# A turn table for attention on all engines, and a scaling step moved from VectorE to ScalarE

**Profiler page.** The page is one execution under the profiler, slowest core; times in us unless marked ns, Lnnn a source line. Parts: engine busy times, 40 slices in busy tenths (PEclk is TensorE's granted clock), DMA queues, the critical chain, the costliest instruction groups (busy, mean ns, idle before and its releaser), DMA issues.

```text
span 527.1 us, 12474 instructions
## 1 busy us (share of the span) xinstructions
PE 400.2 (76%) x3581; PEld 258.9 (49%) x3582; DVE 341.1 (65%) x885; ACT 273.6 (52%) x524; POOL 207.8 (39%) x368
## 2 busy tenths in 40 slices
PE   0553695977768496664839369999999999999996
PEld 0422342443424253331414145678777777777775
DVE  8075666788959777895764374546566555656575
ACT  0334576575738567472554232356655655565630
POOL 3430103213451806344242371025555555555560
PEclk9996598777969788795777788999999999999999
DMA  7977545263555537364464349436888888874487
GB/s 219 343 185 218 182 145 188 83 197 133 191 165 167 205 117 240 133 191 155 134 209 155 132 146 323 143 113 191 260 262 257 258 264 263 265 217 138 130 339 299
DMA packets 76737, 104.81 MB, mean 199 GB/s; under 512 B 12630, under 2 KB 57782, under 8 KB 76694
## 3 DMA queue, kind: packets, MB, share of 16 engines
q1 hardware_dynamic: 56886, 70.57, 43.2%
q10 hardware_dynamic: 13712, 15.47, 9.9%
q0 software_dynamic: 6096, 18.23, 9.3%
HBM read 57.33 MB, written 46.91 MB: 198 GB/s over the span
## 4 chain that ended last, share of the span: by engine, by line
PE 47%; DMA 14%; DVE 10%; POOL 8%; issue 8%; SPq 5%; ACT 4%; another core or an unknown queue 2%; ACTq 1%; DVEq 0%; POOLq 0%; PEldq 0%
PE ps L1138 11%; PE ps L1158 8%; DMA split_weights<-pk 7%; DVE nmx L1250 5%; PE ps L954 5%; POOL rows_by_expert L576 5%; PE ps L958 4%; DMA rows_by_expert<-filling 3%; DMA ctxb<-picked_rows 3%; PE ps L1150 3%; PE ps L1120 3%; PE ps L1041 2%; PE ps L937 2%; ACT wide L675 2%
## 5 line engine op out<-in xcount | busy, mean ns | idle before, releaser
L1250 DVE TENSOR_REDUCE nmx<-ps 128x4 f32<-128x1024 f32 x64 | 75.7, 1220 | 33.9 <-PE ps L923 33.6
L1138 PE MATMUL ps<-wide,bxT 128*128 x474 | 83.7, 313 | 0.7 <-ACT bxT L832 0.7
L625 POOL DMA_INDIRECT picked_rows<-by,bid x79 | 77.9, 986 | 15.1 <-POOL tick L624 13.7
L675 ACT ACTIVATE wide<-ps 128x1024 f32<-128x1024 f32 x64 | 62.7, 1017 | 24.9 <-PE ps L937 20.8
L1476 DVE SCALAR_TENSOR_TENSOR bh<-ps,bx,bsg 128x176 f32<-128x176 f32 x79 | 31.7, 401 | 62.1 <-ACT bsg L848 39.9
L832 ACT ACTIVATE bxT<-ps 128x512 f16<-128x512 f16 x79 | 47.2, 597 | 42.0 <-PE ps L1120 18.4
L1158 PE MATMUL ps<-wide,bhT 88*128 x474 | 65.0, 273 | 0.2
L576 POOL DMA_INDIRECT rows_by_expert<-pay,place x48 | 50.0, 1043 | 13.3 <-issue 13.3
L1138 PEld LDWEIGHTS ps<-wide,bxT 128*128 128x128 f16 x474 | 43.1, 98 | 17.1 <-issue 1.0
L954 PE MATMUL ps<-wide,vM 128*32 128x256 f32 x512 | 49.3, 462 | 1.7 <-ACT wide L675 1.7
L520 POOL TENSOR_TENSOR vM<-v,zeros 128x32 f32<-128x32 f32 x64 | 14.7, 267 | 88.1 <-PE ps L958 88.1
(11 more groups left out here) (210 smaller groups left out, 697.3 us busy)
## 6 DMA issues: line engine op xcount, KB each, us to landing
bx<-rows_by_expert ACTq DMA_DIRECT2D x72, 160.0 KB
split_weights<-pk SPq DMA_DIRECT2D x32, 352.0 KB
wide<-split_weights SPq DMA_DIRECT2D x32, 352.0 KB
raw<-in_L_ffn_gate_w SPq DMA_DIRECT2D x32, 176.0 KB
raw<-in_L_ffn_up_w SPq DMA_DIRECT2D x32, 176.0 KB
raw<-in_L_ffn_down_w SPq DMA_DIRECT2D x32, 176.0 KB
split_weights<-pk SPq DMA_DIRECT2D x32, 176.0 KB
wide<-split_weights SPq DMA_DIRECT2D x32, 176.0 KB
```

The lines of the kernel that those rows point to most:

```text
L625: nc.gpsimd.indirect_dma_start(PICKED, bass.IndirectOffsetOnAxis(ap=bid[:, j:j + 1], axis=0), by[:, j, :], None).then_inc(placed[j], 16)
L675: act.activation(Pb[:, u % NP, :, :, :], ring(f"B{u}").rearrange("p (i s t) -> p i s t", i=2, s=KT), ACT.Exp, scale=SCALE).then_inc(emptie ...
L1138: last = pe.matmul(ps[:, buf, 0:2 * M], bxT[:, buf, a, k, :], ring_w[:, bass.ds(given[u] + (2 * k + w) * 2 * M, 2 * M)], start=(n == 0), s ...
L1250: dve.tensor_reduce(nmx[:, :, J, 2 * pair:2 * pair + 2, ROW].rearrange("p c g -> p g c"), ring(f"A{u}").rearrange("p (i c s) -> p i c s", ...
```

**Timings so far.**

| what | us |
|---|---|
| median of 3 runs (526.83 to 531.02) | 526.91 |
| the profiled execution | 528.98 |
| span of its instructions | 527.1 |
| busy in the span: PE / DVE / ACT / POOL | 400.2 / 341.1 / 273.6 / 207.8 |

**Reference program.**

```
x = x + tanh(g_xattn) * xattn(layernorm(x), ctx)     # 16 heads of 8 channels, softmax over 256 keys, projection Wo
x = x + tanh(g_ffn)   * ffn(layernorm(x))            # router of 32 experts, best 6 of the best 4 groups,
                                                     # SiLU(g)*u experts of width 176, and a shared expert
layernorm(x) = (x - mean) / sqrt(var + 1e-5)
```

**Change tried.** Four tables get a new order, and with it the slots of the ring change. In `TURNS` B2 moves to the front; PROJ, B3 and B4 stand ahead of XT. `ACT_TURNS` runs three exponentials first, and has a new job `norm`, behind B3. `DVE_TURNS` loses `norm`, starts with four reductions, and moves each `weights` job. In `POOL_TURNS` `context` moves ahead of `root`, and `xT` ahead of `row`; `root` stands behind the three `send` jobs in both tables. The scale 1/T leaves `norm` and goes into `square`, with epsilon scaled to match. The last batch's `norm`, after the periods, stays on VectorE. The setup names its PSUM slots directly, and two banks used after the periods change places.

```diff
-ACT_TURNS = ["next x", "B0", "B1", "weights0", "WO", "weights1", "B2", "square", "PROJ", "XT", "B3",
-         "KS", "LG", "QS", "weights2", "B4", "B5", "weights3", "B6", "B7", "keep"]
+ACT_TURNS = ["B0", "B1", "B2", "next x", "weights0", "WO", "weights1", "square", "PROJ", "B3", "norm", "B4", "XT",
+             "KS", "B5", "weights2", "QS", "LG", "B6", "B7", "weights3", "keep"]
...
-RANK_BANK, COUNT_BANK = 4, 2
+RANK_BANK, COUNT_BANK = 2, 4
...
-TURNS = ["B0", "B1", "A0", "A1", "WO", "B2", "PROJ", "A2", "A3", "A4", "XT", "B3", "A5",
-         "KS", "LG", "QS", "A6", "B4", "A7", "B5", "RK", "NMT", "B6", "B7"]
-
-POOL_TURNS = ["values", "send0", "send1", "send2", "root", "split", "context", "row", "xT"]
-
-DVE_TURNS = ["A0", "A1", "weights0", "residual", "route1", "norm", "A2", "A3", "A4", "weights1", "A5",
-         "route2", "A6", "A7", "weights2", "places", "route0", "weights3", "maxima", "out"]
+TURNS = ["B0", "B1", "B2", "A0", "A1", "WO", "A2", "A3", "A4", "PROJ", "A5", "B3", "B4", "XT", "KS", "A6", "B5",
+         "A7", "RK", "QS", "LG", "B6", "NMT", "B7"]
+
+POOL_TURNS = ["values", "send0", "send1", "send2", "context", "root", "split", "xT", "row"]
+
+DVE_TURNS = ["A0", "A1", "A2", "A3", "residual", "A4", "route1", "weights0", "A5", "route2", "weights1", "A6", "A7",
+             "places", "weights2", "maxima", "route0", "weights3", "out"]
...
-                act.activation(squares[:, :], xc[:, :], ACT.Square, scale=T ** -1.5, accum_out=ve2[:, :]).then_inc(squared, 1)
+                act.activation(squares[:, :], xc[:, :], ACT.Square, scale=T ** -0.5, accum_out=ve2[:, :]).then_inc(squared, 1)
+
+            def norm_x1(n, kind):
+                c = n - 2
+                if kind > 2:
+                    wait_filled(act, "XT", n - 1)
+                act.wait_ge(pay_step, 3 * c)
+                act.wait_ge(rooted, 2 * c + 2)
+                act.activation(xn2[:, :], xc[:, :], ACT.Identity, bias=zeros[:, 0:1], scale=s0[:, 0:1]).then_inc(rs_step, 1)
...
+                if not isinstance(n, int) or n > 2:
+                    dve.wait_ge(rs_step, c)
                 step(dve.tensor_scalar(xc[:, :], xs[:, c, :], float(T), st2[:, 0:1], ALU.mult, ALU.subtract))
...
-                dve.tensor_scalar(xn2[:, :], xc[:, :], s0[:, 0:1], 1.0 / T, ALU.mult, ALU.mult).then_inc(rs_step, 1)
+                dve.tensor_scalar(xn2[:, :], xc[:, :], s0[:, 0:1], None, ALU.mult).then_inc(rs_step, 1)
```

More of the change, by code:

```diff
@@ L221, in build, with pair @@
         ps = stack.enter_context(nc.psum_tensor("ps", [128, 8, 512], F32))
+        def pair(s):
+            return ps[:, 2 * s:2 * s + 2, :].rearrange("p a b -> p (a b)")
         def ring(job):
-            s = slot(job)
-            return ps[:, 2 * s:2 * s + 2, :].rearrange("p a b -> p (a b)")
+            return pair(slot(job))
         def od(par):
@@ L639, in _ @@
             act.wait_ge(wt_filled, 1)
-            act.activation(wT[:, :, :], ring("A0")[:, 0:512].rearrange("p (a b) -> p a b", a=4), ACT.Copy)\
+            act.activation(wT[:, :, :], pair(2)[:, 0:512].rearrange("p (a b) -> p a b", a=4), ACT.Copy)\
                .then_inc(wt_ready, 1)
@@ L679, in _ @@
             act.wait_ge(proj0_filled, 1)
-            evacuate_qkv(ring("A1"), qkv0_ready, 0)
+            evacuate_qkv(pair(0), qkv0_ready, 0)
             act.wait_ge(qs0_filled, 1)
             act.wait_ge(setup_done, 2)
-            stack_q(ring("B0"), 0, stacks0_ready)
+            stack_q(pair(0), 0, stacks0_ready)
             act.wait_ge(ks0_filled, 1)
-            stack_k(ring("A0"), 0, stacks0_ready)
+            stack_k(pair(2), 0, stacks0_ready)
             act.wait_ge(stacks0_ready, 2)
@@ L746, in period @@
                         continue
-                    if not has(kind, {"next x": "PROJ", "square": "WO"}.get(job, job)):
+                    if not has(kind, {"next x": "PROJ", "square": "WO", "norm": "WO"}.get(job, job)):
                         continue
@@ L754, in period @@
                         square(n)
+                    elif job == "norm":
+                        norm_x1(n, kind)
                     elif job[0] == "B":
@@ L878, in _ @@
             for i in range(4):
-                last = pe.transpose(ring("A0")[:, 128 * i:128 * i + 128], wnat[:, i, :], ident[:, :])
+                last = pe.transpose(pair(2)[:, 128 * i:128 * i + 128], wnat[:, i, :], ident[:, :])
             last.then_inc(wt_filled, 1)
@@ L904, in _ @@
             pe.wait_ge(ctx_placed, 2)
-            project(ring("A1"), 0, 0, proj0_filled)
+            project(pair(0), 0, 0, proj0_filled)
             pe.matmul(od(1)[:, 0:1], wT[:, 3, :], bias[:, 2:3], start=True, stop=True).then_inc(bias_filled, 1)
@@ L908, in _ @@
             pe.wait_ge(setup_done, 2)
-            stack_rows(ring("B0"), 0, qs0_filled)
-            stack_rows(ring("A0"), 1, ks0_filled)
+            stack_rows(pair(0), 0, qs0_filled)
+            stack_rows(pair(2), 1, ks0_filled)
             pe.wait_ge(stacks0_ready, 2)
@@ L1192, in _ @@
             dve.memset(minus_half[:, :], -0.5)
-            dve.memset(eps[:, :], EPS)
+            dve.memset(eps[:, :], EPS * T * T)
             dve.memset(ones[:, :], 1.0).then_inc(memsets, 1)
@@ L1352, in period @@
                         residual(n)
-                    elif job == "norm" and has(kind, "WO"):
-                        norm_x1(n, kind)
                     elif job == "places" and has(kind, "RK"):
```

**Outcome.** Faster: a run takes 4.9% less time than it did.

The changed kernel takes 502.19 us, the median of 4 runs (498.24 to 504.27), against 526.87 for 4 runs of the kernel before on the same chip: 24.7 us less, ratio 0.951 (95% interval 0.945 to 0.958). The forecast was 494 with a range of 483 to 511. So the sign and the range held, and the gain was three quarters of what was forecast (32.9 from 526.91). Repeated later beside other runs, the same kernel gave 501.74 (ratio 0.948, 0.942 to 0.955).

The account below looks back on a forecast made before the run. A ring of waits, with VectorE busiest and the late root paid twice, bounds the kernel. Gains of 29 (periods 2 to 7), 2 (period 1) and 3 (period 8) sum to 34, giving 493, forecast as 494; range 483 to 511.

Parts of the forecast that it names:

- covered, with 1 us to spare: Periods 2 to 7: other work on VectorE and TensorE hides the late root, with about 1 us to spare.
- The slower rival: Late `norm` on ScalarE stops ScalarE and TensorE at one point; 32.6 us a period, kernel 538; chance 0.05.
- a cover too thin: Sign of a wrong forecast: VectorE idles ahead of A6 with ScalarE at `norm`.
- Waits of VectorE in a period 1.6 forecast: 1.1 us for the late NMT plus 0.5 us for two short A job waits, in each period.
- delay `maxima` by 1.1 us a period: `weights2` on ScalarE waits for the store of `weights0`, QS queues behind it, NMT comes late: 1.1 us a period.
- period 8, +3 forecast: Period 8: B3, the first weighing and B4 go ahead of the wait for `norm`; 3 us won, between 1 and 4.
- not 29: Periods 2 to 7: 26.0 us a period instead of 30.8, so 184.97 falls to 156, 29 us won.
- The walk: Job-by-job timeline of one new period on each engine, from the start of `out`, using the old rows' pitches.
- the floor of 24.4 us a period: VectorE's own instructions in one old period: 30.81 us less three waits (5.33) and `norm` (1.07).
- The granted clock was to reach 0.9: TensorE's granted clock in periods 2 to 7 was to come near 0.9, from 0.80 before.
- the rival of the low clock: TensorE's weighings stay at the low clock, A7 2 to 3.5 us late; period about 28.3, kernel 508; chance 0.14.
- the rival of the stores: A store takes 9 us, NMT 3.2 us late; period about 28, kernel 510; chance 0.08; sign: ScalarE waits over 3 us.

Follow-up runs that it names:

- the delayed root: The changed kernel with four extra powers ahead of the root on GpSimd, making it 2.3 us later: 512.48 us, ratio 0.972.
- the root ahead of the sends: The changed kernel with the root moved between the first and second pair of sends on GpSimd: 515.67 us, ratio 0.977.
- light GpSimd: The changed kernel with three GpSimd steps on 8 columns or 16 of 256, the rest zeros, so output not the reference's: 502.23 us, ratio 0.955.
- the earlier store: The changed kernel with SyncE issuing an expert's store ahead of the next expert's three loads: 496.17 us; same edit in the kernel before: 525.8 us.
- `weights2` at another place: The changed kernel with `weights2` behind QS on ScalarE and behind `maxima` on VectorE: 501.3 us, ratio 0.951.
- the sends were moved: The changed kernel with, in period 8 alone, `context` and the root ahead of the six sends on GpSimd: 500.43 us, ratio 0.951.

**Why the prediction was right in kind and 8 us off in size.**

**Right: who waits, not when the root comes.** The root was forecast 11 to 12 us behind `values` and came at 10.3 in the period shown (9.5 to 10.7 in all six), no earlier than before. VectorE's wait for it went with the order alone (506.44 us with `norm` still on VectorE). The claim that it is covered, with 1 us to spare, was tested by the delayed root and held on the mean: 0.7 to 0.9 us. The slower rival, ScalarE and TensorE both stopped at one point, exists as a mechanism: the delayed root shows it at 512, and the root ahead of the sends reaches 516 by another way to it, GpSimd standing still with work behind it. In the changed kernel it occurs in one period of six: at 91.70 VectorE waits 2.56 us for A6 behind `norm` and the root. That is the sign that the prediction had set for a cover too thin, and 1.59 us of ScalarE is over the 1 us that it allowed.

**Right: the small prices.** `norm` on ScalarE 0.60 forecast, 0.59 found. Waits of VectorE in a period 1.6 forecast, 1.67 found, and ScalarE does wait for the store ahead of `weights2`. But in the forecast this was to delay `maxima` by 1.1 us a period; `maxima` waited 2.8 us over all six periods, and 5.0 us were ahead of A jobs. That the total came out is luck.

**The term that failed most: period 8, +3 forecast, -3.9 found.** Two things about the marks and one stall, to be kept apart. First, before, route0 and `weights3` stood ahead of `maxima`, and `out` right behind it, 1.1 us later. In the new order they stand between the two, and `out` follows 3.9 to 4.9 us behind `maxima` in the six periods ahead of the last mark. The mark moved against the work by some 3 us: the last mark comes early, and its work is paid for in period 8. Second, the stall ahead of the first `out` of period 8, 4.27 us where it was 2.23: 2 us more. Third, the end of the window. A stall of the same kind stands ahead of the last `out` in both kernels (4.66 us before, at 294.40; 4.72 after, at 265.26), and after the change it already falls into the last weighing, whose last group comes in pieces:

```profile
258.57 1.21 PE L966 MATMUL ps<-wide,vM 128*32 128x256 f32 x8
...
260.62 1.11 PE L970 MATMUL ps<-wide,onesM 128*32 128x256 f32 x4 [0.17 <-issue]
262.08 0.38 PE L970 MATMUL ps<-wide,onesM 128*32 128x256 f32 x1 [0.35 <-issue]
```

So the window ends at 262.50, 2.8 us ahead of the last `out`, where it ended 5.6 us ahead of it before, and period 8 is charged 2.8 us that "the rest" gets back. Cut at `out` instead, the traces read:

| stretch | before | after | gain |
|---|---|---|---|
| up to the first `out` | 80.2 | 76.1 | 4.1 |
| six periods, `out` to `out` | 185.2 | 164.3 | 20.9 |
| from there to the last `out` | 28.9 | 24.9 | 4.1 |
| behind the last `out` | 232.7 | 235.3 | -2.6 |

So period 8 itself won about what was forecast for it, which fits TensorE's earlier weighing, though no run tests that alone; the forecast was missed in the six periods (20.9, not 29) and behind the last `out`, where 2.6 us were lost and not nothing. The walk followed a period in full swing and did not go over the edge from the seventh to the eighth.

**The second: the floor of 24.4 us a period taken as fixed.** 159.70 less the waits of 10.0 leaves 149.7, or 24.95 for a period, 0.55 more than the floor; six times that, and 0.4 of waits, is the 3.7 us by which periods 2 to 7 missed, cut at `maxima`. The steps grew by more than that. All six periods of before, less their waits (36.5 us) and `norm` (4.5 busy), leave 144.0 us, 24.0 a period: the one period that the floor was taken from was 0.4 dearer than the mean. From 144.0 to 149.7 the steps grew by 5.7 us. In the period of before that the floor came from, VectorE stood still for 3.38 us while GpSimd worked. Once it no longer idles, more of its work lies beside GpSimd's and takes longer. A stretch taken from the trace is a price under the overlap of that trace. The light GpSimd shows at the same time that this was a miss of the sum rather than the lever: with most of the growth gone, busy time fell by 5.0 us and the time by nothing that can be measured.

Smaller ones: period 1 won 4.0, not 2, within its bounds. The granted clock was to reach 0.9 and got to 0.84: PROJ still runs at the low level, and so does a part of the first weighing: in the period from 178.11 one group of four (0.86 us to the next, which then come 0.43 apart), in the last of the six all four (1.08 us each from 219.66), and there VectorE waits 1.46 us for A7, at 228.13. That is the sign that was set for the rival of the low clock, in one period of six; no run here changed the clock alone. That 0.2 us came back behind the mark of the last weighing, against 0 forecast, is luck: the shift of the mark covers a loss of 2.6. One sum of the prediction does not come out as written: a period of 28 gives 17 us for periods 2 to 7, so the 510 of the rival of the stores leaves out the 4 us that the rival of the clock adds beside it.

**The rival of the stores had part of the truth.** It was given 0.08 with NMT late and a period of 28. The period came out at 26.6 and ScalarE's longest wait for a store at 2.7 us, under the 3 of its sign, so it wasn't that; but the stores held some 6 us of 502, which only the earlier store set free, and neither the light GpSimd nor `weights2` at another place did.

**Open.** What stops VectorE and ScalarE around the sends of period 8 and behind it, and why it does not in periods 4 to 7, which have the same sends. Where the 2.6 us behind the last `out` are lost. What sets the last 1.8 us a period beyond VectorE's own work with the store first (154.20 less 143.51 over six). Whether the light GpSimd adds anything to that.

**What to carry to other kernels.**

When a result comes late, look first at what is queued behind its reader. Here moving the reader and its neighbours won 20 us with the result as late as before, and making the result earlier by moving its producer lost 13, because the producer then waited for its own input with other work behind it. A store that frees a buffer belongs ahead of loads that nobody waits for on the same queue (3 us in the old order, 6 in the new). And when periods of two orders are compared, cut both at work that holds the same place in both, here `out` and not `maxima`, or the first and last stretch get what the others lose. An end mark that a stall can fall on either side of does the same.

**What was not expected of the hardware.**

VectorE's steps from SBUF to SBUF stretch beside GpSimd's: L1357 took 1.64 us beside L515 and 0.68 alone, a copy of 128x8 took 0.93 us beside L528. Over periods 2 to 7 L1357 takes 860 ns on the mean where L1343 took 736. ScalarE's `norm` kept its 0.59 us beside L515. The Trainium skill describes such a lock between the two engines, for some of VectorE's instructions, and that ScalarE has no part in it ("SBUF — State Buffer", section "SBUF: two separate sides"). By that rule, in which whoever starts first holds the other up, the rows agree in part: L1357, started 0.3 us after L515, ends 0.55 us after it, at 196.10 and 195.55; but the copy that starts at 192.01 ends with L528, at 192.94 and 192.90, and L528 started only at 192.44. The prediction named the lock and hung no number on it; the floor was the number that should have.

Around the six sends of period 8 VectorE and ScalarE both start again at the same moment, 240.38, after 4.27 and 5.04 us, 0.9 us behind the last send (238.53 and 0.96). TensorE's last weighing for that `out` had ended at 237.21, so 3.2 us of it are not a wait for TensorE; before, they were 1.6 (263.82 to 265.46). TensorE's matmuls then come in pieces with gaps that nothing in the trace explains:

```profile
237.15 0.54 PE L949 MATMUL ps<-q2S,kB 32*128 32x256 f16 x5
...
238.03 0.42 PE L949 MATMUL ps<-q2S,kB 32*128 32x256 f16 x6 [0.34 <-issue]
...
238.77 0.28 PE L949 MATMUL ps<-q2S,kB 32*128 32x256 f16 x1 [0.32 <-issue]
```

When the sends were moved, the stall moved with them (251.59, 1.0 us behind the last send). The other stall, at 265.26, also lies behind six sends. But in the kernel before `out` starts at 265.46 with the fifth send on its way and the sixth at 266.43, so it is not the end of the sends that lets VectorE go on. That the stall hangs on the sends is likely from one run, not shown, and by what way is open.
